# A gated cross-attention and expert layer on one core: the output projection's loop order, key chunk outside to row tile outside

## The chip, the cores and the metric

The kernel runs on one core of one Trainium2 chip. The metric is device time in microseconds for one execution. Three executions of the kernel before took 391.81, 392.45 and 392.78 us, a median of 392.45 us. The profiled execution is the one of 391.81 us; its span from the first to the last instruction is 390.0 us.

## The reference

The layer has two halves, each added to its input through the tanh of a gate. Eight batches of 256 rows with 128 features go through 16-head attention against a context, then through a layer of eight experts of which each row uses one. Everything is fp32. Cut to what matters:

```python
q = (layernorm(x) @ Wq + bq)              # 8 x 256 x (16 heads x 64)
k, v = ctx @ Wk + bk, ctx @ Wv + bv       # ctx: 8 x 1601 x 128
scores = q @ k.T / 8                      # per head; masked and causal: row i sees keys 0..i
out = (softmax(scores) @ v)               # 8 x 256 x 1024
x = x + tanh(g_xattn) * (out @ Wo + bo)   # the output projection: 1024 -> 128
e = argmax(layernorm(x) @ Wr + br)        # one of 8 experts for each row
x = x + tanh(g_ffn) * sum_i(relu(xi @ W1[i] + b1[i]) @ W2[i] + b2[i])   # xi: x's rows with e == i, else 0
```

Since row i sees only keys up to i, only the first 256 context rows enter the scores; the mean over all 1601 is kept for rows that are wholly masked.

## The kernel before

The 16 heads are worked as eight pairs (`PAIRS = 8`), the 256 rows of a batch as two tiles of 128 (`QT = 2`). There are eight batches. `batch(b)` is written out for batch 0, run in a loop for batches 1 to 6 (`Fori(1, B - 1)`), and written out again for batch 7. Each engine has such a `batch` of its own, and the order within it is by hand; semaphores tie them.

In each turn j of TensorE's `batch(b)` (one pair of heads a turn) stand, in this order: `scores` of the pair three turns ahead, `transpose_probs` of the next pair (two heads), `project_q` and `project_kv` of pair j-1 of the next batch, some single products, and `values(p, j)`, which writes the pair's attention output into the PSUM bank `ps_o`. ScalarE's `keep_oT` copies that with its bias into `o_T[:, j, :]` (line 549) and raises `oT_kept`. On ScalarE the copy of a turn stands behind the two heads' four exponentials (line 557), `keep_q` for even pairs (line 535) and `keep_kv` (lines 540 and 542). Of the last turn, j = 7, ScalarE therefore works four exponentials, `keep_q`, the two copies of `keep_kv` and then the copy of `o_T` of pair 7.

After the eighth turn follows `output_projection(b)`: 16 products, for each of eight chunks c of 128 of the 1024 features (chunk c is head pair c) and for each of two row tiles t. Product (c, t) has `o_T[:, c, t*P:(t+1)*P]` as its stationary operand, `wo_s[:, c, :]` as its moving one, and adds to `ps_w[:, t*P:(t+1)*P]`. Ahead of it stand waits on `slots_ready` and `y_kept`; ahead of chunk 6 and of chunk 7 stand waits on `oT_kept` for that pair. In batches 1 to 6 the order is `values`, `output_projection(b)`, `project_q(b+1, 7)`, `project_kv(b+1, 7)`; in batch 0 `project_kv(1, 7)` stands ahead of the projection. Batch 7 doesn't call it: `last_projection` spreads its products over the turns.

The result in `ps_w` is read by VectorE's `second_norm` (line 786) in turn 0 of the next batch. All matmuls but the transposes are issued on line 1158 (`mm`); a product of fp32 operands leaves two LDWEIGHTS and two MATMUL records in the trace, so the 16 products of one projection are 32 records.

After batch 7 comes the expert half: rows scattered by expert into a buffer in HBM, loaded again in tiles of 128, and two products a tile.

Of the kernel before, what the change touches and what calls it, by code (L numbers as in the profile page):

```python
# [29 lines left out]
QT = S // P  # L30
NT = B * QT
PAIRS = H // 2
# [28 lines left out]
class Count:  # L61
# [9 lines left out]
    def wait(self):  # L71

        self.engine.wait_ge(self.sem, self.base + self.n)
# [21 lines left out]
def flamingo_layer(nc, x, ctx_in, mask, g_attn, g_ffn, wq, bq, wk, bk, wv, bv, wo, bo, w1, b1, w2, b2, wr, br, out):  # L95
    ctx = ExitStack()
    with ctx:
# [6 lines left out]
        def sem(name):  # L104
            return ctx.enter_context(nc.semaphore(name))
# [166 lines left out]
        pv_done, oT_kept = sem("pv_done"), sem("oT_kept")  # L272
# [881 lines left out]
        def _(pe):  # L1154
            t_ = nc.tensor

            def mm(out_, lhsT, rhs, start=True, stop=True, loose=False):
                return t_.matmul(out_, lhsT, rhs, start=start, stop=stop, skip_group_check=loose)  # L1158
# [89 lines left out]
            def output_projection(b):  # L1248
                wait(pe, slots_ready, b)
                pe.wait_ge(y_kept, b + 1)  # L1250
                for c in range(PAIRS):
                    if c >= PAIRS - 2:
                        pe.wait_ge(oT_kept, 8 * b + c + 1)
                    for t in range(QT):
                        last = mm(ps_w[:, t * P:(t + 1) * P], o_T[:, c, t * P:(t + 1) * P], wo_s[:, c, :],
                                  start=c + t == 0, stop=c == PAIRS - 1, loose=True)
                last.then_inc(wo_done, 1)

            def norm_transposes(b, upto):
# [90 lines left out]
            def batch(b, first=False, last=False):  # L1350
# [39 lines left out]
                if last:  # L1390
                    last_projection(PAIRS - 1)
                elif first:
                    project_kv(b + 1, 7)
                    output_projection(b)
                    project_q(b + 1, 7)
                else:
                    output_projection(b)
                    project_q(b + 1, 7)
                    project_kv(b + 1, 7)
# [119 lines left out]
```

## Time and profile before

| | |
|---|---|
| runs | 391.81, 392.45, 392.78 us; median 392.45 us |
| profiled execution | 391.81 us, span 390.0 us, mean granted TensorE clock 0.973 |
| TensorE matmuls | busy 358.8 us, 92% of the span |
| TensorE weight loads | busy 289.4 us, 74% |
| VectorE, ScalarE, GpSimd | busy 277.4, 247.4 and 193.7 us |
| start of the output projection in batches 0 to 6 | 63.64, 99.35, 135.69, 172.01, 208.35, 244.68, 281.00 us |

All times in the views are microseconds from the start of the span. A matmul's end in the trace is modelled, so that neighbouring matmuls overlap there; the distance from start to start is the better measure of what one costs. Busy time is no statement on what bounds the kernel; the chain of waits is.

### The profile page before, as it was taken

What the parts mean: (1) busy time and instruction counts of PE and PEld (TensorE: products, weight loads), DVE (VectorE), ACT (ScalarE), POOL (GpSimd) and SP (SyncE); (2) the same over time, 40 slices, a digit from 0 to 9 for tenths busy, and PEclk for the clock granted to TensorE, in tenths of its full rate; (3) what the DMA queues carried; (4) which work ended last, traced back from release to release, by engine and by line L of the source; (5) the groups of instructions that cost most, each with busy time, mean ns of one, the idle gap of its engine ahead of it and who ended that gap; (6) DMA issues with size and microseconds to landing.
All of it is one profiled execution on the core that took longest, in us unless ns stands there. A gap on an engine that the chain in (4) does not pass through costs nothing.

```text
span 390.0 us, 11299 instructions
## 1 busy us (share of the span) xinstructions
PE 358.8 (92%) x2829; PEld 289.4 (74%) x2829; DVE 277.4 (71%) x1300; ACT 247.4 (63%) x908; POOL 193.7 (50%) x373
## 2 busy tenths in 40 slices
PE   3969998999999999999999999999999978759991
PEld 2847777677877787787778778877877757659991
DVE  3289993988598959868895989598856654645661
ACT  1767874687586758766875886677745424536670
POOL 7047363456537634673564566446643522253553
PEclk9999999999999999999999999999999975989997
DMA  7898201001100200030003002000000037333320
GB/s 211 200 366 209 87 26 60 3 2 53 61 0 0 84 27 0 0 111 0 0 2 109 0 0 90 34 0 0 0 27 3 3 114 239 115 97 90 90 60 12
DMA packets 20552, 25.21 MB, mean 65 GB/s; under 512 B 3545, under 2 KB 16677, under 8 KB 20528
## 3 DMA queue, kind: packets, MB, share of 16 engines
q1 hardware_dynamic: 18544, 19.40, 16.8%
q0 software_dynamic: 1984, 5.53, 3.9%
q8 instruction: 10, 0.16, 0.2%
q14 instruction: 14, 0.11, 0.1%
HBM read 18.48 MB, written 6.90 MB: 65 GB/s over the span
## 4 chain that ended last, share of the span: by engine, by line
PE 82%; DVE 4%; issue 3%; DMA 3%; ACT 3%; another core or an unknown queue 1%; DVEq 1%; SPq 1%; POOL 1%; ACTq 0%; POOLq 0%
PE ps_kv L1158 16%; PE ps_o L1158 14%; PE ps_s L1158 13%; PE ps_t L1231 12%; PE ps_w L1158 9%; PE ps_q L1158 8%; PE ps_t L1158 7%; DVE masked L752 1%; ACT prob L557 1%; DMA sorted_rows<-rows,slot_i 1%; DMA bias_rows<-in_L_ffn_b 1%; PE ps_s L1436 1%; ACT hidden L656 1%; PE ps_w L1263 1%
## 5 line engine op out<-in xcount | busy, mean ns | idle before, releaser
L422 POOL TENSOR_SCALAR prob<-prob,row_inv 128x128 f32<-128x128 f32 (+1 forms) x256 | 104.7, 428 | 138.9 <-DVE row_inv L765 138.9
L557 ACT ACTIVATE prob<-masked,neg_max 128x128 f32<-128x128 f32 (+1 forms) x256 | 113.4, 444 | 68.0 <-DVE neg_max L752 68.0
L752 DVE CUSTOM_DVE_ANT_0 masked<-ps_s,mask_now 128x128 f32<-128x128 f32 (+1 forms) x256 | 78.9, 353 | 23.8 <-PE ps_s L1158 19.7
L771 DVE COPY prob_T<-ps_t 128x384 f32<-128x384 f32 x128 | 67.4, 548 | 1.2 <-PE ps_t L1231 1.2
L1158 PE MATMUL ps_s<-k_T,q_T 64*128 64x128 f32 (+1 forms) x512 | 59.3, 350 | 1.9 <-DVE neg_max L752 1.8
L1231 PEld LDWEIGHTS ps_t<-ident,prob 128*128 128x128 f32 x384 | 41.1, 141 | 22.6 <-issue 16.8
L1231 PE MATMUL ps_t<-ident,prob 128*128 128x128 f32 x384 | 56.3, 282 | 1.5 <-DVE prob_T L771 1.3
L1158 PE MATMUL ps_o<-prob_T,v_nat 128*64 128x256 f32 (+1 forms) x512 | 55.7, 339 | 0.0
L557 ACT ACTIVATION_READ_ACCUMULATOR prob<-masked,neg_max 128x1 f32 x256 | 47.9, 187 | 0.0
L1158 PEld LDWEIGHTS ps_o<-prob_T,v_nat 128*64 128x64 f32 x512 | 31.0, 136 | 17.4 <-issue 2.1
L1158 PEld LDWEIGHTS ps_s<-k_T,q_T 64*128 64x128 f32 x512 | 33.6, 186 | 12.3 <-issue 11.1
L540 ACT ACTIVATE k_T<-ps_kv,bias_T 128x256 f32<-128x256 f32 x56 | 25.7, 459 | 18.1 <-PE ps_kv L1158 18.1
L1158 PE MATMUL ps_q<-in_T,wq_s 128*128 128x256 f32 x118 | 36.6, 392 | 0.5 <-ACT in_T L530 0.4
L549 ACT ACTIVATE o_T<-ps_o,bias_T 128x256 f32<-128x256 f32 x64 | 29.9, 467 | 10.4 <-PE ps_o L1158 10.4
L1158 PEld LDWEIGHTS ps_kv<-wv_s,in_T 128*128 128x128 f32 x224 | 33.8, 191 | 2.9
L775 DVE TENSOR_SCALAR q_T<-ps_q,bias_T 128x256 f32<-128x256 f32 x29 | 13.8, 477 | 29.6 <-PE ps_q L1158 29.6
L1158 PE MATMUL ps_kv<-in_T,wk_s 128*128 128x256 f32 x112 | 33.4, 380 | 1.3 <-ACT v_nat L542 1.3
L1158 PE MATMUL ps_kv<-wv_s,in_T 128*128 128x128 f32 x224 | 34.0, 274 | 0.0
L499 POOL DMA_INDIRECT out<-tile_out,tile_in x23 | 22.6, 985 | 21.3 <-DVE tile_out L1092 10.6
L1158 PE MATMUL ps_t<-tile_T,w_now 128*128 128x128 f32 x184 | 27.5, 298 | 4.4 <-ACT tile_T L651 3.8
L1158 PEld LDWEIGHTS ps_t<-tile_T,w_now 128*128 128x128 f32 x184 | 25.0, 211 | 5.5 <-ACT hidden L656 3.7
L656 ACT ACTIVATE hidden<-ps_t,w_now 128x128 f32<-128x128 f32 x92 | 26.2, 373 | 3.8 <-remote 3.4
(196 smaller groups left out, 574.9 us busy)
## 6 DMA issues: line engine op xcount, KB each, us to landing
ctx_buf<-in_ctx SPq DMA_DIRECT2D x8, 768.0 KB
tile_in<-sorted_rows SPq DMA_DIRECT2D x24, 128.5 KB
sorted_rows<-pad_rows POOLq DMA_DIRECT2D x6, 385.5 KB, 4.4
packs<-in_L_ffn_W SPq DMA_DIRECT2D x1, 2048.0 KB
packs<-in_L_ffn_W SPq DMA_DIRECT2D x8, 256.0 KB
ctx_nat<-in_ctx SPq DMA_DIRECT2D x8, 128.0 KB, 4.1
x_nat<-in_x SPq DMA_DIRECT2D x1, 896.0 KB, 9.1
sorted_rows<-pad_rows SPq DMA_DIRECT2D x2, 385.5 KB, 3.0
```

The lines of the kernel that those rows point to most:

```text
L422: g.tensor_scalar(prob[:, slot, lo:hi], prob[:, slot, lo:hi], row_inv[:, slot, t:t + 1], 1.0, ALU.mult, ALU.mult).then_inc(prob_ready, 1)
L499: g.indirect_dma_start(out=out_rows, out_offset=bass.IndirectOffsetOnAxis(ap=tile_in[:, r, 2 * D:ROW].bitcast(i32), axis=0), in_=tile_out[ ...
L540: s.activation(k_T[:, j, :], bank[:, 0:S], ACT.Identity, bias=bias_T[:, PAIRS + j:PAIRS + j + 1]).then_inc(k_kept, 1)
L549: s.activation(o_T[:, j, :], ps_o[:, 0:S], ACT.Identity, bias=bias_T[:, 2 * PAIRS + j:2 * PAIRS + j + 1]).then_inc(oT_kept, 1)
L557: s.activation(prob[:, slot, lo:hi], masked[:, slot % 2, lo:hi], ACT.Exp, bias=neg_max[:, slot, t:t + 1], scale=-1.0, accum_out=row_sum[:, ...
L656: s.activation(hidden[:, r % 2, c * P:(c + 1) * P], ps_h[r % 2][:, c * P:(c + 1) * P], ACT.Relu, bias=w1_now[:, r % 2, B1_AT + c:B1_AT + c ...
L752: v.tensor_tensor_reduce(out=masked[:, slot % 2, lo:hi], in0=ps_s[slot % 2][:, lo:hi], in1=mask_now[:, lo:hi], scale=-SCALE, scalar=FLOOR, ...
L771: v.tensor_copy(prob_T[:, slot % TSLOTS, :], ps_t[slot % 2][:, 0:W3]).then_inc(probT_kept, 1)
L775: v.tensor_scalar(q_T[:, j, :], bank[:, 0:S], bias_T[:, j:j + 1], None, ALU.add).then_inc(q_dve, 1)
L1158: return t_.matmul(out_, lhsT, rhs, start=start, stop=stop, skip_group_check=loose)
L1231: last = t_.transpose(ps_t[slot % 2][:, i * P:(i + 1) * P], prob[:, slot, i * P:(i + 1) * P], ident[:, :])
L1263: last = t_.transpose(ps_w[:, S + t * P:S + (t + 1) * P], rows[:, t, D:2 * D], ident[:, :])
```

## The change

The two loops of `output_projection` change places: the row tile t is now outside, the chunk c inside. The waits for the copies of pairs 6 and 7 stay ahead of chunks 6 and 7, in the first row tile alone. The start flag stands on the first product of each row tile, where before it stood on the first product of the bank alone.

```diff
             def output_projection(b):
                 wait(pe, slots_ready, b)
                 pe.wait_ge(y_kept, b + 1)
-                for c in range(PAIRS):
-                    if c >= PAIRS - 2:
-                        pe.wait_ge(oT_kept, 8 * b + c + 1)
-                    for t in range(QT):
+                for t in range(QT):
+                    for c in range(PAIRS):
+                        if t == 0 and c >= PAIRS - 2:
+                            pe.wait_ge(oT_kept, 8 * b + c + 1)
                         last = mm(ps_w[:, t * P:(t + 1) * P], o_T[:, c, t * P:(t + 1) * P], wo_s[:, c, :],
-                                  start=c + t == 0, stop=c == PAIRS - 1, loose=True)
+                                  start=c == 0, stop=c == PAIRS - 1)
                 last.then_inc(wo_done, 1)
```

`loose` only turns off a check of accumulation groups when the kernel is built; no instruction depends on it. The products, their operands and their number are the same.

## Rows read from the trace of the kernel before

**Rows 1.** The page: busy us (share of the span) and instructions of each engine.
```profile
PE 358.8 (92%) x2829; PEld 289.4 (74%) x2829; DVE 277.4 (71%) x1300; ACT 247.4 (63%) x908; POOL 193.7 (50%) x373
```
**Rows 2.** The chain of waits, batch 2's end and batch 3: start, us, what.
```profile
134.96 0.80 PE ps_o L1158 x8
135.76 3.77 PE ps_w L1158 x32
139.53 0.43 PE ps_q L1158 x2
139.97 0.88 PE ps_kv L1158 x6
...
145.55 0.62 PE ps_q L1158 x2
...
149.74 0.43 PE ps_q L1158 x2
...
172.08 0.98 PE ps_w L1158 x7
```
**Rows 3.** Groups of instructions by line and form: busy us, mean ns of one.
```profile
L1158 PE MATMUL ps_w<-wo_s,o_T 128*128 128x128 f32 x224 | 26.8, 278 | 0.0
```
**Rows 4.** The chain of waits in batch 0.
```profile
46.78 1.79 PE ps_w L1158 x16
...
63.81 3.57 PE ps_w L1158 x32
```
**Rows 5.** Timeline of PE, end of batch 2: start, us, [idle before <-releaser].
```profile
135.69 3.84 PE L1158 MATMUL ps_w<-wo_s,o_T 128*128 128x128 f32 x32
139.37 0.60 PE L1158 MATMUL ps_q<-in_T,wq_s 128*128 128x256 f32 x2
```
**Rows 6.** Timeline of ACT, end of batch 2 and start of batch 3.
```profile
132.88 0.47 ACT L549 ACTIVATE o_T<-ps_o,bias_T 128x256 f32<-128x256 f32 x1
134.83 0.40 ACT L557 ACTIVATE prob<-masked,neg_max 128x128 f32<-128x128 f32 x1 [1.48 <-DVE neg_max L752]
...
137.31 0.37 ACT L542 ACTIVATE v_nat<-ps_kv 128x256 f32<-128x256 f32 x1
137.58 0.47 ACT L549 ACTIVATE o_T<-ps_o,bias_T 128x256 f32<-128x256 f32 x1
140.88 0.47 ACT L540 ACTIVATE k_T<-ps_kv,bias_T 128x256 f32<-128x256 f32 x1 [2.84 <-PE ps_kv L1158]
...
144.84 0.58 ACT L530 ACTIVATE in_T<-ps_q 128x512 f32<-128x512 f32 x1
```
**Rows 7.** Timeline of PEld (weight loads), start of batch 3.
```profile
145.47 0.30 PEld L1158 LDWEIGHTS ps_q<-in_T,wq_s 128*128 128x128 f32 x2 [0.16 <-ACT in_T L530]
```
**Rows 8.** Timeline of PE and ACT, end of batch 1.
```profile
99.35 3.84 PE L1158 MATMUL ps_w<-wo_s,o_T 128*128 128x128 f32 x32
...
101.08 0.47 ACT L549 ACTIVATE o_T<-ps_o,bias_T 128x256 f32<-128x256 f32 x1
```
**Rows 9.** Timeline of PE and ACT, end of batch 6.
```profile
281.00 3.84 PE L1158 MATMUL ps_w<-wo_s,o_T 128*128 128x128 f32 x32
...
282.89 0.47 ACT L549 ACTIVATE o_T<-ps_o,bias_T 128x256 f32<-128x256 f32 x1
```
**Rows 10.** Timeline of PE and ACT, end of batch 0.
```profile
62.69 0.67 PE L1158 MATMUL ps_kv<-in_T,wk_s 128*128 128x256 f32 x2 [1.34 <-ACT v_nat L542]
...
63.64 3.74 PE L1158 MATMUL ps_w<-wo_s,o_T 128*128 128x128 f32 x32
...
62.44 0.47 ACT L549 ACTIVATE o_T<-ps_o,bias_T 128x256 f32<-128x256 f32 x1
```
**Rows 11.** Timeline of DVE, end of batch 2 and start of batch 3.
```profile
135.19 1.01 DVE L771 COPY prob_T<-ps_t 128x384 f32<-128x384 f32 x2
140.00 0.48 DVE L775 TENSOR_SCALAR q_T<-ps_q,bias_T 128x256 f32<-128x256 f32 x1 [3.80 <-PE ps_q L1158]
...
144.01 0.60 DVE L786 SCALAR_TENSOR_TENSOR rows<-ps_w,tg,residual 128x128 f32<-128x128 f32 x2
```
**Rows 12.** Waits of PEld, from batch 1's projection to batch 6's: total us, times, longest.
```profile
PEld ps_t L1231 <- DVE prob_T L771: 1.7, 5, 0.3
...
PEld ps_q L1158 <- ACT in_T L530: 0.8, 5, 0.2
```
**Rows 13.** The chain of waits, from batch 7 to the experts.
```profile
311.76 0.34 PE ps_t L1231 x3
...
315.96 4.26 DMA sorted_rows<-rows,slot_i
...
323.33 2.07 PE ps_t L1158 x8
...
337.19 0.89 PE ps_t L1158 x8
```
**Rows 14.** Stretches: length, PE, PEld, DVE, ACT, POOL busy, granted clock, DMA share, GB/s.
```profile
62.00:63.70 1.70, 1.01 (x7) 0.99 (x8) 0.00 (x0) 0.91 (x3) 0.83 (x2) 1.00 0.05 10
...
99.30:135.70 36.40, 36.40 (x295) 28.66 (x292) 28.87 (x139) 25.87 (x98) 20.04 (x39) 1.00 0.09 30
...
312.00:332.00 20.00, 15.51 (x95) 13.24 (x94) 10.60 (x58) 6.81 (x19) 4.90 (x7) 0.66 0.53 181
```

## The prediction

> **What bounds the kernel now.** I read four views, in this order. The page's busy times put TensorE first, with 92% of the span [rows 1], but its matmul ends are modelled, so this alone decides nothing. The chain of waits does: from the end of batch 2 through batch 3 to the next projection it consists of TensorE's matmuls and nothing else, and each piece begins where the one before it ends [rows 2]. The whole batch takes 172.08 - 135.76 = 36.32 us, and in the stretch of 36.4 us before it TensorE is busy for all 36.40 [rows 14]. The list of TensorE's waits over five such batches confirms it: beside short issue gaps its weight loads wait 0.8 us in five times for ScalarE's `in_T` and 1.7 us in five times for VectorE's `prob_T` [rows 12]. So in batches 1 to 6 the order in which TensorE's instructions stand is the time, and any idle time put between them is paid in full unless a later wait gives it back. Last come the timelines at the end of a batch, which say what stands ready when.
>
> **What the change leaves alone.** The projection has 16 products in 32 matmul records, seven times (224 records, [rows 3]). It is 32 records still, with the same operands and the same weight loads. In batch 0 the 32 take 3.57 us of the chain, 0.1116 us each [rows 4]. Their order changes in two ways: eight products in a row now add to the same columns of PSUM, where before two regions took turns, and the moving operand is new each time, where before two neighbours shared it. The trace has exactly that pattern elsewhere, in batch 0: `wv_through_wo` adds eight products in a row to one region with a new moving operand each time, and its 16 records take 1.79 us, 0.1119 us each [rows 4]. The difference over 224 records is 224 x 0.0003 = 0.07 us, nothing. As bounds I take this price and zero, since the row is the same shape in the same bank. The second start flag costs no instruction.
>
> **What the change moves: a wait.** The copy of pair 7's attention output stood ahead of chunk 7, that is ahead of product 15 of 16, behind 28 records. It now stands ahead of product 8, behind 14 records. The cover shrinks by 14 x 0.1116 = 1.56 us. The wait for pair 6 moves from behind 24 records to behind 12, but that copy ended at 132.88 + 0.47 = 133.35 us, more than 2 us before the projection begins at 135.69 [rows 5, 6]: nothing.
>
> For pair 7 in batch 2: the projection's first record starts at 135.69 and `project_q` behind it at 139.37, 3.68 us for 32 records, where 32 x 0.1116 = 3.57 [rows 4, 5]. The difference, 0.11 us, is what a product costs whose weights could not be loaded ahead; the projection begins so in batches 1 to 6 now. Record 15 would then start at 135.69 + 0.11 + 14 x 0.1116 = 137.36 us. ScalarE's copy of pair 7 starts at 137.58 and ends at 138.05 [rows 6]. From the end of a copy to TensorE's next load lie 0.05 us: `in_T` ends at 144.84 + 0.58 = 145.42 and the load starts at 145.47 [rows 6, 7]. So product 8 starts at 138.10, 0.74 us late, and it has not loaded its weights ahead, another 0.11: **0.85 us**. Today the same wait is passed unseen, since product 15 starts at 135.69 + 0.11 + 28 x 0.1116 = 138.92, 0.8 us after the copy.
>
> In batch 6 the copy starts 282.89 - 281.00 = 1.89 us after the projection [rows 9], as in batch 2 (137.58 - 135.69 = 1.89); batches 3 to 5 lie between these and follow the same code in the same loop, so I count five batches at 0.85. In batch 1 the distance is 101.08 - 99.35 = 1.73 us [rows 8]: 0.16 less, 0.69 us. In batch 0 the order is another one: the copy of `o_T` starts at 62.44 and ends at 62.91, before the projection starts at 63.64, because `project_kv` and its wait of 1.34 us lie between [rows 10]: nothing. Batch 7 does not call the function: nothing. The sum is 5 x 0.85 + 0.69 = **4.9 us**.
>
> Can ScalarE be earlier in the changed kernel? Its work from 134.83 to 138.05 is without a gap and begins with a wait of 1.48 us for VectorE's maxima [rows 6]. None of it waits for the projection. Its start hangs on VectorE, and VectorE's backlog is cleared in each batch: after the copy of `prob_T` it idles for 3.80 us until `project_q`'s product [rows 11]. A delayed projection makes that idle time 4.65 us and shifts the rest with TensorE, so the stall neither grows nor shrinks from batch to batch.
>
> Bounds for one stall. Low: ScalarE's neighbouring records overlap by 0.10 us (`v_nat` runs to 137.68, the copy behind it starts at 137.58 [rows 6]), so the result may be there up to 0.10 earlier, and the reload may be hidden: 0.85 - 0.21 = 0.64. High: the release takes as long as the 0.16 us that a weight load idled for `in_T` [rows 7], and the reload of a chunk costs twice 0.11: 0.85 + 0.22 = 1.07. Over the batches that is 3.7 to 6.3 us. I take 0.85, made of the nearest rows.
>
> **What stands behind the wait.** On TensorE: product 8, the eight products of row tile 1, `project_q`, `project_kv` and all of the next batch. VectorE's `q_T` and ScalarE's `k_T` wait for those two; both engines already idle there, 3.80 and 2.84 us, and simply start later [rows 6, 11]. The reader of the projection, `second_norm`, starts at 144.01, 4.6 us after the last product [rows 5, 11]: it has cover for the delay and isn't on the path. Nothing on GpSimd or SyncE is queued behind this wait but what TensorE's order sets anyway. After batch 7 the chain goes over VectorE, a scatter of 4.26 us and the experts' products [rows 13]; all of that begins with batch 7's products, so the delay passes through.
>
> The profiled execution took 391.81 us (span 390.0 and 1.8 around it): 391.81 + 4.9 = 396.7. It is the fastest of the three; their median is 0.64 higher, and the time of the changed kernel is a median too: 392.45 + 4.9 = **397.4 us**.
>
> **The rivals.**
>
> *Later products pass the waiting one.* The eight products of row tile 1 up to chunk 6 have all they need, and if TensorE took them first, no time would be lost: 392.45 us, or one reload of 0.11 in six batches more, 393.1. Against it stands batch 0: `project_kv` waited 1.34 us for `v_nat`, up to 62.69, while the products of chunks 0 to 6 of the projection behind it lacked nothing (only pair 7's copy was still to come), and no projection record started before 63.64 [rows 10]. The Trainium skill, "PSUM — Partial Sum Buffer", section "Engine vs sequencer instructions", says that matmuls start and complete in program order and only weight loads overlap what is in flight; by that rule the stall stays, and the trace agrees with the 1.34 us of batch 0.
>
> *The delay is given back.* TensorE's later waits could shrink, since the other engines get time to catch up. It decides the sign only if a batch has 0.85 us of waits that don't hang on TensorE itself. The list shows 0.8 us for `in_T` and 1.7 us for `prob_T` in five batches each, 0.5 us a batch [rows 12]; if all of it went, 4.9 - 2.5 = 2.4 us would be left, 394.8 us. But both results come from products of TensorE a few turns before, and shift with it. For no change at all there would have to be waits that the list doesn't show: 392.5 us.
>
> *The clock falls.* Six stalls of 0.85 us could bring TensorE's clock to its lower level (1.2 GHz in place of 2.4). Eight records of an expert's product take 2.07 us in the slow stretch and 0.89 us later, 0.148 us a record more [rows 13]; the granted clock averages 0.66 over 312 to 332 us [rows 14]. If the 18 records after each stall ran so, that is 2.7 us a batch and 16 us in six, 413 us. Against it: around the longer idle time of 1.34 us in batch 0 the granted clock stayed 1.00 [rows 10, 14]. The Trainium skill, "TensorE: Matmul & The Clock Gate", section "A second HAM failure mode: psum-queue depth-cycling", reports a kernel whose frequent short idle times between groups of matmuls made the clock oscillate. By that rule this rival would win; the trace does not bear it out so far, as its 1.34 us idle left the clock at 1.00.
>
> **How the numbers follow.** A measurement of this kernel tells about 0.3%, 1.2 us, from no change. Chances: the stall as computed, 91%; given back in good part but still slower, 3%; the clock falls, 2%; passed over or given back wholly, 3%; something that makes it faster, for which I see no row, 1%. The stall's bounds put the time at 392.45 + 3.7 = 396.2 to 392.45 + 6.3 = 398.8; with half a microsecond of scatter as among the three runs, the low end is 395.7, and the high end already has room: 395.7 to 399.0. Slower by over 0.3%: 91 + 3 + 2 = 96%, less 1% for a mixed case, 95%. Within: 4%. Faster: 1%.
>
> **What would show it.** In the profile of the changed kernel: an idle gap of some 0.7 to 0.8 us on TensorE, released by ScalarE's `o_T` (line 549), inside the projections of batches 1 to 6 and not in batch 0; 14 records before it and 18 after, at 0.112 us each; the projection from start to `project_q` 4.5 us in place of 3.68; batches 37.2 us apart in place of 36.3; the granted clock 1.00 from 99 to 285 us. I am wrong if that gap is missing, if the records' distance isn't 0.112, or if the gap is there and the batches are still 36.3 us apart.

## The result and the profile after

The changed kernel takes 398.24 us (median of four executions, 398.19 to 400.45) against 392.62 us for the kernel before on the same chip: a ratio of 1.0153, 95% interval 1.0109 to 1.0199, so 4.3 to 7.8 us slower. The forecast was 397.4 us within 395.7 to 399.0. Two executions that took over 1.5% longer than the fastest of their kernel are left out of the medians and ratios below: one of 408.09 us, of the kernel with the wait behind 8 records, and one of 396.61 us, of the kernel that copies `in_T` first.

The page of the changed kernel gives its span, busy times, the granted clock by slices, and the shares of the chain by engine:

```profile
span 397.1 us, 11299 instructions
PE 363.3 (91%) x2829; PEld 292.5 (74%) x2829; DVE 277.5 (70%) x1300; ACT 247.6 (62%) x908; POOL 193.6 (49%) x373
...
PEclk9999999999999999999999999999999975878996
...
PE 69%; DVE 8%; issue 7%; ACT 7%; DMA 3%; another core or an unknown queue 1%; DVEq 1%; SPq 1%; POOL 1%; ACTq 0%; POOLq 0%
```

The number of instructions is the same [rows 1], and no engine but TensorE has more busy time to speak of. TensorE's own 4.5 us more are not all due to the change: a second trace of the changed kernel, with a mean granted clock of 0.975 in place of 0.962, has 361.3 us. What moved is the chain. Its shares in the kernel before were:

```profile
PE 82%; DVE 4%; issue 3%; DMA 3%; ACT 3%; another core or an unknown queue 1%; DVEq 1%; SPq 1%; POOL 1%; ACTq 0%; POOLq 0%
```

TensorE had 82% and now has 69%. The rest went to ScalarE, VectorE and issue gaps. That says that somewhere TensorE no longer sets its own pace. It does not say how much that costs: 13% of the span would be 50 us, ten times the loss. Where the chain meets a stall it is followed back through the other engine's queue, so much work that is no later than before is counted to it.

The timeline of PE at the end of batches 1, 2 and 6 of the changed kernel says where (start, us, [idle before <-releaser]):

```profile
100.32 1.83 PE L1158 MATMUL ps_w<-wo_s,o_T 128*128 128x128 f32 x14
102.58 2.27 PE L1158 MATMUL ps_w<-wo_s,o_T 128*128 128x128 f32 x18 [0.43 <-ACT o_T L549]
...
137.38 1.83 PE L1158 MATMUL ps_w<-wo_s,o_T 128*128 128x128 f32 x14
139.78 2.27 PE L1158 MATMUL ps_w<-wo_s,o_T 128*128 128x128 f32 x18 [0.57 <-ACT o_T L549]
...
286.05 1.83 PE L1158 MATMUL ps_w<-wo_s,o_T 128*128 128x128 f32 x14
288.46 2.27 PE L1158 MATMUL ps_w<-wo_s,o_T 128*128 128x128 f32 x18 [0.58 <-ACT o_T L549]
```

Where one row of 32 records stood before [rows 5, 8, 9], there are two, of 14 and of 18, with an idle time between them that ends with ScalarE's copy of `o_T`. That is product 8 waiting for pair 7. The idle time shown, 0.57 us, is shorter than the loss, since a matmul's modelled end reaches into it. The weight load of product 8 shows 0.77 us. The second line below, `project_q` behind batch 6's projection, gives the length of the whole projection: 290.57 - 286.05 = 4.52 us in place of 3.68. It also gives the reload: the 18 records behind the gap take 290.57 - 288.46 = 2.11 us, and 18 x 0.1116 is 2.01.

```profile
139.78 2.08 PEld L1158 LDWEIGHTS ps_w<-wo_s,o_T 128*128 128x128 f32 x18 [0.77 <-ACT o_T L549]
...
290.57 0.60 PE L1158 MATMUL ps_q<-in_T,wq_s 128*128 128x256 f32 x2
```

The list of PEld's waits from batch 1's projection to past batch 6's has them together:

```profile
PEld ps_w L1158 <- ACT o_T L549: 4.5, 6, 0.8
...
PEld ps_t L1231 <- DVE prob_T L771: 1.7, 5, 0.3
...
PEld ps_q L1158 <- ACT in_T L530: 0.8, 5, 0.2
```

A wait has come in, six times, 4.5 us in all. The two that were there are as long as before [rows 12]: nothing was given back. ScalarE's timeline at the end of batch 2 has the copies back to back, as before [rows 6]:

```profile
139.00 0.37 ACT L542 ACTIVATE v_nat<-ps_kv 128x256 f32<-128x256 f32 x1
139.26 0.47 ACT L549 ACTIVATE o_T<-ps_o,bias_T 128x256 f32<-128x256 f32 x1
```

The copy ends at 139.26 + 0.47 = 139.73, and product 8's weight load starts at 139.78, 0.05 us later.

The sharpest measure is the distance between the starts of two projections, since it holds no modelled end. From batch 2's to batch 6's it is (286.05 - 137.38) / 4 = 37.17 us, against (281.00 - 135.69) / 4 = 36.33 before [rows 5, 9]: 0.84 us more for each. From batch 1's to batch 2's it is 37.06 against 36.34, 0.72 more. Batch 6's own stall lies behind its start and is in none of these distances; its idle time is shown as long as that of the others (0.58 us), so it is counted as 0.84 too. The seven projections then cost 0.72 + 4 x 0.84 + 0.84 = 4.9 us.

### The profile page after: what moved, and what is told of

Same layout as the page of the kernel before. It is cut to its first block, busy times and chain, and to the rows that moved or that the text cites. A ratio compares the mean times of both kernels' runs of the same rounds, so it can differ in the third digit from the quotient of the medians.

```text
span 397.1 us, 11299 instructions
## 1 busy us (share of the span) xinstructions
PE 363.3 (91%) x2829; PEld 292.5 (74%) x2829; DVE 277.5 (70%) x1300; ACT 247.6 (62%) x908; POOL 193.6 (49%) x373
## 4 chain that ended last, share of the span: by engine, by line
PE 69%; DVE 8%; issue 7%; ACT 7%; DMA 3%; another core or an unknown queue 1%; DVEq 1%; SPq 1%; POOL 1%; ACTq 0%; POOLq 0%
PE ps_kv L1158 13%; PE ps_o L1158 12%; PE ps_s L1158 11%; PE ps_t L1231 9%; PE ps_t L1158 8%; PE ps_w L1158 7%; PE ps_q L1158 6%; ACT prob L557 3%; DVE masked L752 3%; PE ps_s L1436 1%; DMA sorted_rows<-rows,slot_i 1%; DMA bias_rows<-in_L_ffn_b 1%; DVE rank L847 1%; ACT hidden L656 1%
## 5 line engine op out<-in xcount | busy, mean ns | idle before, releaser
L1158 PE MATMUL ps_t<-tile_T,w_now 128*128 128x128 f32 x184 | 29.0, 309 | 4.6 <-ACT tile_T L651 4.0
L1158 PE MATMUL ps_w<-wo_s,o_T 128*128 128x128 f32 x224 | 28.4, 280 | 3.3 <-ACT o_T L549 3.3
L1158 PEld LDWEIGHTS ps_t<-tile_T,w_now 128*128 128x128 f32 x184 | 26.5, 222 | 5.6 <-ACT hidden L656 3.8
```

## The experiments

**The wait back in its place, the order kept.** The two products of chunk 7 come last; the rest stays in the changed order. Cut from the diff is the call of `mm`, which has the start flag of the kernel before.

```diff
-                for t in range(QT):
-                    for c in range(PAIRS):
-                        if t == 0 and c >= PAIRS - 2:
-                            pe.wait_ge(oT_kept, 8 * b + c + 1)
+                order = [(t, c) for t in range(QT) for c in range(PAIRS - 1)] + [(t, PAIRS - 1) for t in range(QT)]
+                for t, c in order:
+                    if t == 0 and c >= PAIRS - 2:
+                        pe.wait_ge(oT_kept, 8 * b + c + 1)
```

> The changed kernel, but the two products of chunk 7 come last: first row tile 0 with chunks 0 to 6, then row tile 1 with chunks 0 to 6, then chunk 7 of both. The wait for pair 7's copy stands ahead of product 15 again; seven products in a row still add to one region, each with a new moving operand. Theory of the moved wait: no gap from o_T, projection 3.68 us from its start to project_q, batches 36.3 us apart, time as before, 392.6 us (ratio 1.000 to the kernel before). Rival, that the order of the products or the accumulation in a row costs time in itself: 5 to 6 us slower than before, 398 us, with records over 0.112 us apart.

Measured: ratio 1.0002 (0.9974 to 1.0030), 393.21 us. The timeline of PE at the end of batches 2 and 6:

```profile
136.91 3.84 PE L1158 MATMUL ps_w<-wo_s,o_T 128*128 128x128 f32 x32
...
282.23 3.84 PE L1158 MATMUL ps_w<-wo_s,o_T 128*128 128x128 f32 x32
```

One row of 32 records again, 3.84 us as before, and the batches are (282.23 - 136.91) / 4 = 36.33 us apart. Seven products in a row onto one region of PSUM, each with a new moving operand, cost what the alternating ones did.

**The wait alone.** The kernel before, with its own order, and only the wait moved.

```diff
                 for c in range(PAIRS):
-                    if c >= PAIRS - 2:
-                        pe.wait_ge(oT_kept, 8 * b + c + 1)
                     for t in range(QT):
+                        if QT * c + t == 7:
+                            pe.wait_ge(oT_kept, 8 * b + PAIRS)
```

> The kernel before with its own order of products (chunk outside), and only the wait for pair 7's copy moved: ahead of product 8 of 16 (chunk 3, row tile 1). Theory of the moved wait: gap of 0.57 us on TensorE in batches 2 to 6 and 0.43 in batch 1, 4.52 us from start to project_q, and the time of the changed kernel, 4.9 to 5.6 us slower than before, about 397.8. Rival, that the order counts: less slow than the changed kernel, down to 392.6.

Measured: ratio 1.0150 (1.0116 to 1.0185), 398.59 us: the changed kernel's time. PE at the end of batches 2 and 6:

```profile
138.04 1.83 PE L1158 MATMUL ps_w<-wo_s,o_T 128*128 128x128 f32 x14
140.44 2.27 PE L1158 MATMUL ps_w<-wo_s,o_T 128*128 128x128 f32 x18 [0.57 <-ACT o_T L549]
...
286.68 1.83 PE L1158 MATMUL ps_w<-wo_s,o_T 128*128 128x128 f32 x14
```

The rows are the changed kernel's to 0.01 us, and batches are (286.68 - 138.04) / 4 = 37.16 us apart. These two runs together settle it for the batches: the place of the wait is the whole effect, and the order of the products has none. Nor has the second start flag, which the changed kernel has and this one has not.

**The copy earlier.** The changed kernel, with pair 7's copy ahead of `keep_q` and `keep_kv` on ScalarE.

```diff
                             exponential(8 * b + j + AHEAD, h, (2 * (j + AHEAD) + h) % SLOTS)
+                    oT_first = not first and not last and j == PAIRS - 1
+                    if oT_first:
+                        keep_oT(b, 8 * b + j, j)
                     if not last:
...
-                    keep_oT(b, 8 * b + j, j)
+                    if not oT_first:
+                        keep_oT(b, 8 * b + j, j)
```

> The changed kernel, but in the last turn of batches 1 to 6 ScalarE copies o_T of pair 7 ahead of keep_q and keep_kv, not behind them. The copy then starts about 1.0 us earlier, some 0.9 us after the projection's start, and ends at about 1.4 us, ahead of product 8 (1.67 us after the start). Theory: no gap, 3.68 us a projection, 392.6 us, as before the change. k_T and v_nat come 0.36 us later and have 2 us of cover: nothing. Rival, that the wait costs time by its place even when the copy is done: a gap or a reload of 0.11 us a batch stays, 393.3 us; rival, that the later k_T and v_nat stop project_kv: a new gap there, over 394 us.

Measured: ratio 1.0013 (0.9990 to 1.0037), 393.44 us. PE and ACT at the end of batch 2, and PE at the end of batch 6 (the added lines move `mm` to line 1162):

```profile
136.08 3.84 PE L1162 MATMUL ps_w<-wo_s,o_T 128*128 128x128 f32 x32
...
281.33 3.84 PE L1162 MATMUL ps_w<-wo_s,o_T 128*128 128x128 f32 x32
...
136.99 0.45 ACT L549 ACTIVATE o_T<-ps_o,bias_T 128x256 f32<-128x256 f32 x1
137.34 0.46 ACT L535 ACTIVATE q_T<-ps_q,bias_T 128x256 f32<-128x256 f32 x1
```

The copy ends at 137.44, 1.36 us after the projection's start and 0.31 us ahead of product 8 (0.11 + 14 x 0.1116 = 1.67). Batches are (281.33 - 136.08) / 4 = 36.31 us apart, as in the kernel before. The wait stands where the change put it and costs nothing, neither a gap nor a reload; the stall came from ScalarE's queue ahead of the copy. The later `k_T` and `v_nat` stopped nobody.

**The wait at other places.** Four kernels with the order of before and the wait ahead of another product. The edit is that of "the wait alone", with 10, 4, 2 and 0 in place of 7, that is behind 20, 8, 4 and 0 records.

> The kernel before with its own order, and the wait for pair 7's copy ahead of product 11 of 16, behind 20 records. By the sum of the prediction that product starts 0.11 + 20 x 0.1116 = 2.34 us after the projection's start, and the copy is released at 2.41 us in batches 2 to 6 and at 2.25 in batch 1: a stall of 0.07 and the reload of 0.11, 0.18 us, in batches 2 to 6, nothing in batch 1. Batches 36.5 us apart in place of 36.33, about 0.9 us slower in all. Rival, that the wait counts only when its stall is large (a queue of issued products covers a short one): batches 36.33 us apart.

> The kernel before with its own order, and the wait for pair 7's copy ahead of product 5 of 16, behind 8 records. That product starts 0.11 + 8 x 0.1116 = 1.00 us after the projection's start: stall 2.41 - 1.00 = 1.41 and reload 0.11, 1.52 us in batches 2 to 6, 1.36 in batch 1, 9.0 us in all, 402.3 us, with the granted clock 1.00 between 100 and 290 us. Rival, that the lower clock of the run with the wait ahead of product 1 begins at this length already: one or more batches over 38.5 us apart, 405 us and more, granted clock under 1.00 in a stretch behind a stall.

> The kernel before with its own order, and the wait for pair 7's copy ahead of product 3 of 16, behind 4 records. That product starts 0.11 + 4 x 0.1116 = 0.56 us after the projection's start: stall 2.41 - 0.56 = 1.85 and reload 0.11, 1.96 us in batches 2 to 6 and 1.80 in batch 1, batches 38.3 us apart, 11.6 us in all if the clock stays. The run with 1.52 us a stall kept the clock at 1.00 and the one with 2.41 lost it in three batches. Theory that the length of the single stall decides: granted clock 1.00 here too or lower in fewer batches than three. Rival, that any idle time of about 2 us brings the clock down: three or more batches 39.9 us apart, 16 us and more in all.

> The kernel before with its own order, and the wait for pair 7's copy ahead of product 1: no cover. Theory: the copy ends 2.36 us after today's start of the projection in batches 2 to 6 (2.20 in batch 1), release 0.05, and no second reload, since the first product has none loaded ahead anyway: 2.41 x 5 + 2.25 = 14.3 us slower, 406.9 us. Rival, that the delay is partly given back by the other engines: less than 12 us. Rival, that longer stalls bring the clock down: over 16 us, granted clock under 1.00 between 100 and 290 us.

PE at the end of batches 2 and 6, with 20 records ahead of the wait and with 8:

```profile
138.98 4.01 PE L1158 MATMUL ps_w<-wo_s,o_T 128*128 128x128 f32 x32
...
284.96 4.01 PE L1158 MATMUL ps_w<-wo_s,o_T 128*128 128x128 f32 x32
```

```profile
138.91 1.16 PE L1158 MATMUL ps_w<-wo_s,o_T 128*128 128x128 f32 x8
...
290.19 1.16 PE L1158 MATMUL ps_w<-wo_s,o_T 128*128 128x128 f32 x8
```

Measured, as the distance between the starts of two successive projections of batches 2 to 6 where the clock stayed at its upper level, less 36.33 (the row with 14 records is "the wait alone"; with 0 records only one such distance is left, from batch 2 to batch 3). How often the clock fell is read from one traced execution of each kernel:

| records ahead of the wait | stall and reload by the sum, us | measured a batch, us | projections in which the clock fell | time, us | ratio |
|---|---|---|---|---|---|
| 20 | 0.18 | 0.16 | 0 of 6 | 396.4, one run | |
| 14 | 0.85 | 0.83 | 0 of 6 | 398.59 | 1.0150 |
| 8 | 1.52 | 1.49 | 0 of 6 | 401.32 | 1.0187 (1.0153 to 1.0222) |
| 4 | 1.96 | 1.94 | 2 of 6 | 409.94, one run | |
| 0 | 2.41 | 2.45 | 3 of 6 | 414.72 | 1.0558 (1.0508 to 1.0607) |

The sum holds to 0.04 us at each of five places. There is no free short stall, and none is swallowed by products already issued. The totals are a poorer measure. The ratio at 8 records is 7.4 us (6.0 to 8.7; 7.9 between the medians), under the expected 9.0, though the trace has the full 1.49 us in each batch; the control below shows how far such intervals can be trusted. The single run with 20 records took 2.9 us more than the kernel before, where 0.9 was expected; in its trace the distance from batch 0's projection to batch 6's has grown by 0.7 us only, and batch 0's projection starts 3.3 us later, behind instructions that are the same in both kernels.

The last two rows missed in the total by more: with no cover 14.3 us were expected and some 22 measured, and with 4 records 11.6 were expected if the clock stayed, and the one run took 15.8 more. The timeline of PE in the run without cover, batch 2 and batch 3:

```profile
142.63 3.81 PE L1158 MATMUL ps_w<-wo_s,o_T 128*128 128x128 f32 x32 [2.42 <-ACT o_T L549]
...
181.41 5.44 PE L1158 MATMUL ps_w<-wo_s,o_T 128*128 128x128 f32 x32 [2.42 <-ACT o_T L549]
186.69 0.60 PE L1158 MATMUL ps_q<-in_T,wq_s 128*128 128x256 f32 x2
```

Behind the same idle time of 2.42 us the same 32 records took 3.81 us in one batch and 5.44 in the next, 1.63 more. The stretches of the same run around these two (length, busy times of five engines, granted clock, DMA share, GB/s):

```profile
142.00:147.00 5.00, 4.37 (x36) 4.32 (x37) 0.09 (x1) 0.48 (x2) 0.66 (x1) 1.00 0.13 47
181.50:187.00 5.50, 5.50 (x34) 5.47 (x35) 0.00 (x0) 0.00 (x0) 0.00 (x0) 0.69 0.07 24
```

The granted clock was 1.00 in the first and averaged 0.69 in the second: part of that projection ran at the lower level. Three of six batches lost 1.6 us each so, 4.9 us beside the 14.5 us of stalls; the distance from batch 0's projection to batch 6's grew by 236.78 - 217.36 = 19.4 us, and the rest of the 22 lies outside of the projections. With 4 records of cover (an idle time of 1.69 us shown on PE) it was two of six, and the stretches behind the two stalls of that run average 0.57 and 0.66:

```profile
220.00:224.00 4.00, 4.00 (x24) 4.00 (x23) 0.00 (x0) 0.00 (x0) 0.00 (x0) 0.57 0.09 33
...
298.00:303.00 5.00, 5.00 (x30) 4.97 (x30) 0.00 (x0) 0.00 (x0) 0.00 (x0) 0.66 0.07 26
```

In the changed kernel the clock stayed up over all the batches:

```profile
99.00:290.00 191.00, 187.69 (x1495) 147.62 (x1494) 146.55 (x698) 133.13 (x497) 102.97 (x200) 1.00 0.08 27
```

So the rival of the falling clock is real here, but the shortest stall with which it showed, 1.96 us, is more than twice as long as those of the change. The traces don't show why one such stall brought the clock down and the next of the same length did not.

**The copies again, for the rest of the time.** The first trace of the changed kernel is 7.1 us longer than that of before, 2.2 us more than the projections account for: 64.62 - 63.64 = 1.0 us ahead of batch 0's projection, and 1.2 us behind batch 6's. Both kernels ran once more, unaltered.

> The changed kernel once more, unaltered, for its time beside the others and a second trace. Theory of the moved wait: batches 36.89 us apart from batch 1's projection to batch 2's and 37.17 behind it, 0.84 us more than before in each; what the first trace showed beyond the stalls (1.0 us ahead of batch 0's projection, 1.3 us behind batch 6's) is scatter and differs here. Time 4.9 us over the kernel before. Rival, that the change costs something behind batch 6 or ahead of batch 0 too: both surpluses are there again, and the time is 6 to 7 us over the kernel before.

> The kernel before once more, unaltered: a control for what the two traces differ in outside the seven projections, and for the scatter of the times. Every theory: ratio 1.000 to itself within its interval, batches 36.33 us apart. Theory that the surplus outside the projections is scatter: the time from the span's start to batch 0's projection (63.64 us in the first trace) and from batch 6's last projection record to the span's end (105.39) differ here by some tenths to one us, as those of the changed kernel did. Rival, that the change itself lengthens the part behind batch 6: 105.4 us again here, against 106.4 to 106.7 of the changed kernel.

Measured: the changed kernel 399.27 us, ratio 1.0144 (1.0107 to 1.0181), batches 37.15 us apart. The kernel before against itself came to 0.9971 (0.9950 to 0.9993), batches 36.32 us apart. So two identical kernels came out 0.3% apart, 1.1 us, with an interval that leaves out 1, and a difference of that size between two medians means nothing here. From the start of batch 6's projection to the end of the span (the stall of 0.84 taken off where there is one):

| kernel | us |
|---|---|
| before, two traces | 109.0, 109.2 |
| last chunk last; copy earlier | 109.6; 109.0 |
| changed, two traces | 110.2, 110.0 |
| wait alone | 108.9 |

The "wait alone" has the changed kernel's batches and the shortest end of this table. That speaks against the change lengthening the end, and the other traces don't decide it. With the wait behind 20, 8, 4 and 0 records the end, less its own stall and fall of the clock, is 109.5, 110.1, 109.1 and 110.3 us, so the seven traces with a stall lie between 108.9 and 110.3, and the four without between 109.0 and 109.6. The two traces of the one kernel that copies `in_T` first (below) have 107.8 and 110.5. The start scatters as much: in eleven traces the instructions ahead of batch 0's projection are the same, and it starts anywhere from 63.64 us (the kernel before) to 66.91. The 1.0 us ahead of it is therefore no cost of the change.

The medians of the three comparisons with this stall (changed, changed again, wait alone) are 5.3 to 5.8 us over those of the kernel before, 0.4 to 0.9 more than the 4.9 us of the projections. Scatter of this size is shown; that nothing else is in it is not. The granted clock of the last part may be: its mean over the span was 0.975 or more in 2 of the 25 executions with this stall, and in 26 of 63 of the kernel before.

**A wait of before taken away.** ScalarE copies `in_T` ahead of `o_T` in turn 0, with the output projection of before.

```diff
                         keep_y(b)
+                    if j == 0 and not last:
+                        keep_inT(b + 1)
                     keep_oT(b, 8 * b + j, j)
...
-                    if j == 0 and not last:
-                        keep_inT(b + 1)
```

> The kernel before with its own output projection, and on ScalarE in turn 0 of batches 0 to 6 the copy of in_T ahead of the copy of o_T, not behind it. TensorE's wait for in_T ahead of project_q is 0.16 to 0.19 us in each of batches 2 to 6 and 0.42 in batch 1, and ScalarE's copy of o_T ahead of it takes 0.36. Theory: the wait goes, 0.19 x 5 + 0.36 + 0.36 (batch 0) = 1.7 us faster than before, 391 us, ratio 0.996; batches 36.14 us apart. Rival, that another result takes its place (prob_T or the release of PSUM): no change, 392.6 to 393.3 us. Rival, that the copy of o_T, now 0.5 us later, stops the next values: slower.

> The kernel with in_T copied ahead of o_T once more, for its time, which the first runs left open (batches 35.99 us apart in the trace and no faster in the median). Theory that the scatter hid it: batches 35.99 us apart again, 5 x 0.34 + 0.07 = 1.8 us less in the middle, and a time 1.5 to 2 us under the kernel before, ratio 0.995 to 0.996. Rival, that the time is given back outside the batches: the trace shows a longer start or end by 1.8 us, ratio 1.000.

Measured: ratio 0.9990 (0.9962 to 1.0017), then 0.9980 (0.9953 to 1.0007). PE at the end of batches 2 and 6:

```profile
136.44 3.84 PE L1158 MATMUL ps_w<-wo_s,o_T 128*128 128x128 f32 x32
...
280.41 3.84 PE L1158 MATMUL ps_w<-wo_s,o_T 128*128 128x128 f32 x32
```

Batches are (280.41 - 136.44) / 4 = 35.99 us apart, 0.34 less than before and more than the 0.19 expected; the second trace has 35.99 too. From batch 0's projection to batch 6's it is 215.60 us against 217.36. The wait for `in_T` is gone from the list of PEld's waits. But the times don't show it: neither interval leaves out 1. The two traces of this one kernel say what stands in the way. The stretch of the experts, first trace and second:

```profile
345.00:388.00 43.00, 31.59 (x280) 31.40 (x280) 22.29 (x69) 22.32 (x85) 19.25 (x20) 0.96 0.26 70
```

```profile
345.00:388.00 43.00, 34.21 (x280) 34.02 (x280) 22.30 (x69) 22.30 (x85) 19.16 (x20) 0.88 0.25 69
```

The same 280 matmuls took 31.59 us at a granted clock of 0.96 and 34.21 at 0.88, and the spans are 388.2 and 390.7 us. A gain of 1.8 us sits in the batches and is shown by the traces; that the kernel is faster for it is not shown. Nor need the lower clock be chance: the mean granted clock of this kernel was 0.973 at most in its 24 executions (median 0.966), while 26 of the 63 executions of the kernel before had 0.975 or more (median 0.973). So something of the gain may be lost again in the last part each time. No run here separates that from scatter.

## Why the prediction held, and where it was short

- **The bound.** TensorE's order was the time, and the stall went through in full: 0.84 us in the distance of each batch, with the two older waits unchanged at 1.7 and 0.8 us.
- **No cost of the order itself.** Shown by "last chunk last" and "the wait alone". The neighbour row used for it, 0.1119 us a record [rows 4], pointed the right way.
- **The stall.** 0.85 us forecast in batches 2 to 6, 0.84 measured; 0.69 in batch 1, 0.72 measured; nothing in batch 0, where the distance to batch 1's projection is 100.32 - 64.62 = 35.70 us, as 99.35 - 63.64 = 35.71 before. Of its parts the release is 0.05 us as taken, and the reload of 0.11 is borne out by the 0.10 us that the 18 records behind the gap take beyond their price, and by the places of the wait, which fit the sum with it. The idle gap of 0.7 to 0.8 us named as a sign is there for the weight load (0.77); on the row of matmuls it is 0.57, since the modelled end hides part of it.
- **What hid it before.** 14 more records. The forecast put the copy 0.8 us ahead of the wait behind 28 records, and by the same sum it comes 0.07 us too late for a wait behind 20. With 28 the wait shows nothing, and with 20 it cost 0.16 us a batch.
- **Rival: later products pass.** Did not happen: 14 records, the gap, then 18.
- **Rival: given back.** No batch gave anything back.
- **Rival: the clock.** Its granted value was 1.00 from 99 to 290 us. The evidence cited against it, one idle time of 1.34 us, was enough for this change, but it could not say what longer ones do. The price of this rival, 2.7 us a batch, was too high: where the clock did fall, it cost 1.6 us. The rule of "TensorE: Matmul & The Clock Gate" in the Trainium skill, section "A second HAM failure mode: psum-queue depth-cycling", that idle times between groups of matmuls can make the clock oscillate, agrees with the run without cover (0.69 behind a stall) and not with the changed kernel (1.00).
- **The total.** 4.9 us were forecast and the median moved 5.6; the interval of 4.3 to 7.8 holds the forecast. What the sum left out is the time around the batches. The text took half a microsecond of scatter from three runs, at the low end of the range only, and two traces of one kernel differ by 2.5 us in span. The median lies 0.8 us inside the high end, and one of the four executions, of 400.45 us, lies beyond it.

## What to carry to other kernels

A loop order inside an accumulation is also an order of waits: exchange two loops and the operand that is ready last moves from the end of the sequence to its middle. Count the records between the first product and the last operand's wait, multiply by their distance, and compare with the end of the copy on the other engine; here that sum held to 0.04 us at five places. Where an order must stay, look at the other end of the wait: moving the copy ahead of two others in ScalarE's queue removed the whole stall, without touching TensorE.

## What the runs showed of the hardware that was not expected

One idle time in an otherwise busy batch can bring TensorE's granted clock down, and does not do so each time. With a stall of up to 1.5 us in each batch it stayed at its upper level (2.4 GHz) in all six; with 1.96 us it fell to the lower level (1.2 GHz) in two of six, with 2.42 us in three of six, and each fall cost 1.6 us. Identical batches of one execution thus took 38.8 or 40.4 us. These are counts from one trace for each length, not a threshold.

In the last part, where TensorE is not always busy, the same matmuls took 31.59 us at a granted clock of 0.96 and 34.21 at 0.88. That difference alone, 2.6 us, is larger than the gain of 1.8 us that the traces show in the batches.
